# First layer of a graph network: the running sums of a block's last two tiles made by TensorE in PSUM

**Profiler page.** How to read it: one execution, slowest core, us unless ns; L and a number is a source line. 1 busy time by engine, 2 the same in 40 slices (tenths; PEclk the granted TensorE clock), 3 DMA queues, 4 the chain that set the end, 5 groups by cost and what they waited for, 6 DMA issues and landing times. The chain is left out here.

```text
span 11052.6 us, 166045 instructions
## 1 busy us (share of the span) xinstructions
PE 9244.5 (84%) x41310; PEld 6675.2 (60%) x41310; DVE 9264.0 (84%) x14779; ACT 8261.0 (75%) x16314; POOL 7022.7 (64%) x6233
## 2 busy tenths in 40 slices
PE   5888888888888349997997588888799979988997
PEld 2333333333333137776886577778788768877886
DVE  8999999999999888884555699999478857876776
ACT  4888888888888238885886488888488858866885
POOL 3444444446556537776776777776377767776776
PEclk8888888788888579998998799999799989998998
DMA  3445545455545448886996211111599969987995
GB/s 124 184 184 185 189 184 187 183 190 186 187 180 186 161 165 307 301 298 201 287 286 186 53 46 46 45 46 37 160 328 328 300 221 327 326 264 259 328 327 185
DMA packets 756893, 2256.63 MB, mean 204 GB/s; under 512 B 278665, under 2 KB 426782, under 8 KB 679934
## 3 DMA queue, kind: packets, MB, share of 16 engines
q10 hardware_dynamic: 161280, 1027.68, 25.8%
q1 hardware_dynamic: 395150, 984.91, 25.5%
q0 software_dynamic: 200304, 242.20, 9.6%
HBM read 1321.84 MB, written 932.33 MB: 204 GB/s over the span
## 5 line engine op out<-in xcount | busy, mean ns | idle before, releaser
L617 POOL DMA_INDIRECT h<-in_x,idx x1568 | 1670.3, 1065 | 1732.5 <-DVE PX L759 933.2
L707 ACT ACTIVATE PX<-PX,h 128x16 f32<-128x16 f32 x12544 | 2528.6, 295 | 6.4
L2088 PE MATMUL PS<-mhr,lhs 128*128 128x392 f32 x6272 | 1253.2, 356 | 195.5 <-DVE lhs L2252 195.4
L2055 POOL DMA_INDIRECT myg<-node_table,mix x784 | 1132.9, 1445 | 401.8 <-issue 235.2
L654 PE MATMUL PS<-M,minus_ident 128*128 128x512 f32 x1568 | 1128.0, 841 | 282.9 <-DVE M L743 282.6
L2151 ACT ACTIVATE mhr<-mhb 128x1568 fp32r<-128x1568 bf16 x784 | 1141.9, 1505 | 281.8 <-DVE mhb L2242 239.6
L2088 PEld LDWEIGHTS PS<-mhr,lhs 128*128 128x128 f32 x6272 | 1147.2, 193 | 277.3 <-ACT mhr L2151 218.0
L1568 PEld LDWEIGHTS PS<-every_weight,dstf 128*128 128x128 f32 x8960 | 1216.4, 191 | 134.4 <-DVE dstf L1700 36.0
L1568 PE MATMUL PS<-every_weight,dstf 128*128 128x144 f32 (+1 forms) x8960 | 1245.8, 282 | 24.4 <-DVE dstf L1700 24.0
L642 PE MATMUL PS<-waug,efT 17*128 17x256 f32 x6272 | 985.6, 443 | 147.0 <-DVE e L719 116.6
L642 PEld LDWEIGHTS PS<-waug,efT 17*128 17x128 f32 x6272 | 655.3, 206 | 734.2 <-issue 374.6
(11 more groups left out here) (441 smaller groups left out, 20662.3 us busy)
## 6 DMA issues: line engine op xcount, KB each, us to landing
softmax_maxima<-M SPq DMA_DIRECT2D x196, 1024.0 KB, 4.0
softmax_denominators<-ST SPq DMA_DIRECT2D x196, 1024.0 KB
softmax_numerators<-ST SPq DMA_DIRECT2D x196, 1024.0 KB
one_hot_rows_of_sources<-r0hb ACTq DMA_DIRECT2D x224, 896.0 KB
r1hb<-one_hot_rows_of_sources ACTq DMA_DIRECT2D x224, 896.0 KB
c0hb<-one_hot_rows_of_sources ACTq DMA_DIRECT2D x224, 896.0 KB
c1hb<-one_hot_rows_of_sources ACTq DMA_DIRECT2D x224, 896.0 KB
c2hb<-one_hot_rows_of_sources ACTq DMA_DIRECT2D x224, 896.0 KB
```

What stands on the lines that cost most here:

```text
L617: PO.indirect_dma_start(h[b.k][:, q, :], None, io["x"], bass.IndirectOffsetOnAxis(ap=idx[b.k][:, q:q + 1], axis=0))\
L707: act = S.activation(PX[b.k][:, 1, t, D * i:D * i + D], PX[b.k][:, 0, t, D * i:D * i + D], ACT.Copy, scale=h[b.k][:, t, i:i + 1])
L2055: PO.indirect_dma_start(yg[b.k][:, q, :], None, table8, bass.IndirectOffsetOnAxis(ap=ix[b.k][:, q:q + 1], axis=0)).then_inc(m_g[b.k], 16)
L2088: mm = PE.matmul(PS[:, 6 + k, 0:A7 // 2], lhs[(G * b.k + q) % 2][:, 2 * two + r, part, :], hr[(2 * G * b.k + j) % 4][:, r, k * A7 // 2:(k ...
```

**Timings so far.**

- median of three runs: 11046.39 us (11045.09 to 11049.04)
- span of the profiled execution: 11052.6 us
- first layer, 276 to 3600 us: VectorE busy: 3301.56 of 3324 us
- the same: TensorE, ScalarE busy: 2774.72, 2755.38 us
- the same: granted clock of TensorE: 0.82

**Task.**

```python
w_m = (efeat @ W_msg + b_msg).reshape(E, in_f, -1)
w_a = (efeat @ W_attn + b_attn).reshape(E, in_f, -1)
h_src = feat[src][:, :, None]
e1 = w_m * h_src
e2 = w_a * h_src
seg_max = jax.ops.segment_max(e2, dst, num_segments=N)
ex = jnp.exp(e2 - seg_max[dst])
denom = jax.ops.segment_sum(ex, dst, num_segments=N)
attn = ex / denom[dst]
ft = jax.ops.segment_sum(e1 * attn, dst, num_segments=N)
return ft.sum(axis=1)
```

**Modification.**

- VectorE makes sums of tiles 0 to 5 alone. For tiles 6 and 7 TensorE adds the products (times the identity) and the sum of the tile before (times a diagonal of the flags) in one PSUM bank, and ScalarE copies the bank to SBUF. ScalarE also makes the two diagonals of a block.
- These sums take two PSUM banks (6 and 7). The difference `below` keeps two, 4 and 5, which serve first tiles 4 to 7 and then tiles 0 to 3: the logits of tiles 0 to 3 are put back only when the first exponential has read the banks.
- VectorE's share of the product by the source features grows from four tiles to five and ScalarE's falls from four to three. It moves, as does the first half of the messages, from the turn of `c` to that of `a`.
- The logits have two buffers, the sums two where they had four. The order of every engine is written anew.

The diff, cut to its core (what it takes away stands in the kernel above):

```diff
-        ST = [sb(f"ST{k}", [CH, 2, TB0, C2], F32, L) for k in range(U0)]
+        ST = [sb(f"ST{k}", [CH, 2, TB0, C2], F32, L) for k in TWO]
         minus = sb("minus_ident", [128, 128], F32, L)
-        e2 = sb("e2", [CH, TB0, C2], F32, L)
+        e2 = [sb(f"e2{k}", [CH, TB0, C2], F32, L) for k in TWO]
         PX = [sb(f"PX{k}", [CH, 2, TB0, C2], F32, L) for k in range(U0)]
         wa = PS[0:CH, 0:2, :].rearrange("p b (t c) -> p (b t) c", c=C2)
         wm = PS[0:CH, 2:4, :].rearrange("p b (t c) -> p (b t) c", c=C2)
-        below = PS[0:CH, 4:8, :].rearrange("p b (t c) -> p (b t) c", c=C2)
+        below = PS[0:CH, 4:6, :].rearrange("p b (t c) -> p (b t) c", c=C2)
+        FIRST = 6
+        ON_PE = TB0 - FIRST
+        chained = [[sb(f"keep_diag{k}{q}", [CH, CH], F32, L) for q in range(ON_PE)] for k in TWO]
...
-        OWN = 4
+        OWN = 5
+        l_dg, l_ps, l_sp = sem("l_dg"), sem("l_ps"), sem("l_sp")
...
+        def sum_ps(q):
+            return PS[0:CH, 6 + (q - FIRST) % 2, :]
+        def summed(b):
+            return (l_sp, b.count(ON_PE, ON_PE)) if ON_PE else (l_s, b.count(TB0, TB0))
...
             def put_back(b, n):
                 PE.wait_ge(l_e2, b.count(2, 1 + n // 2))
...
+                if n > 1:
+                    if due(m := b.on(-1).count(3, 2)):
+                        PE.wait_ge(l_ex, m)
+                else:
+                    PE.wait_ge(l_ex, b.count(3, 1))
+                PE.matmul(PS[0:CH, 4 + n % 2, :], ident[:, :], e2[b.k % 2][:, 2 * n:2 * n + 2, :], start=True, stop=False)
             def less_maxima(b, n):
                 PE.wait_ge(l_bw, b.count(TB0 - 1, TB0 - 1 - 2 * n))
...
+                mm = PE.matmul(PS[0:CH, 4 + n % 2, :], minus[:, :], M[b.k % 2][:, 2 * n:2 * n + 2, :], start=False, stop=True)
                 if n % 2 == 0:
                     mm.then_inc(l_le, 1)
...
+            def add_products(b, q):
+                PE.wait_ge(l_p, b.count(2, 2))
+                if due(n := b.count(ON_PE, q - FIRST - 1)):
+                    PE.wait_ge(l_sp, n)
+                PE.matmul(sum_ps(q), ident[:, :], PX[b.k][:, :, q, :], start=True, stop=False)
+            def add_sums(b, q):
+                PE.wait_ge(l_dg, b.count(1, 1))
+                if q == FIRST:
+                    PE.wait_ge(l_s, b.count(FIRST, FIRST))
+                else:
+                    PE.wait_ge(l_sp, b.count(ON_PE, q - FIRST))
+                PE.matmul(sum_ps(q), chained[b.k % 2][q - FIRST][:, :], ST[b.k % 2][:, :, q - 1, :],
+                          start=False, stop=True).then_inc(l_ps, 1)
+            def steps(b, a, c):
+                tiles = list(range(FIRST, TB0)) if c else []
+                if c:
+                    weigh_messages(c, 1)
                 if a:
                     less_maxima(a, 3)
...
+                if b:
+                    weigh_logits(b, 0)
                 if a:
                     less_maxima(a, 2)
+                    put_back(a, 1)
+                    put_back(a, 0)
+                    weigh_messages(a, 0)
                     less_maxima(a, 1)
+                if tiles:
+                    add_products(c, FIRST)
+                if a:
                     less_maxima(a, 0)
...
+                if tiles:
+                    add_sums(c, FIRST)
+                if b:
+                    weigh_logits(b, 1)
+                for q in tiles[1:]:
+                    add_products(c, q)
+                    add_sums(c, q)
+                if b:
+                    put_back(b, 3)
+                    put_back(b, 2)
+            def body(b):
+                steps(b, b.on(-1) if b.on(-1).exists() else None, b.on(-2) if b.on(-2).exists() else None)
             def last(b):
...
+                steps(None, b, b.on(-1))
+                steps(None, None, b)
+                PE.wait_ge(*summed(b))
                 search_tensor()
...
+            loop(PE, body, NB0, TB0, last=last, u=U0)
...
         def l0_scalar():
+            def diagonals(b):
+                if not ON_PE:
+                    return
+                S.wait_ge(l_fl[b.k], b.slot(16, 16))
+                for q in range(FIRST, TB0):
+                    act = S.activation(chained[b.k % 2][q - FIRST][:, :], ident[0:CH, 0:CH], ACT.Copy, scale=flb[b.k][:, q, 1:2])
+                act.then_inc(l_dg, 1)
             def exp_half(b, half):
                 S.wait_ge(l_le, b.count(2, 2 - half))
...
+                if due(summed(b.on(-U0))[1]):
+                    S.wait_ge(*summed(b.on(-U0)))
+                S.activation(PX[b.k][:, 0, 4 * half:4 * half + 4, :], below[:, :, :], ACT.Exp).then_inc(l_ex, 1)
+            def exp_factor(b):
+                S.wait_ge(l_a, b.count(1, 1))
+                S.activation(cf[b.k % 2][:, :], cf[b.k % 2][:, :], ACT.Exp).then_inc(l_ex, 1)
+            def by_source(b, n):
+                t, half = OWN + n // 2, n % 2
+                if n == 0:
+                    S.wait_ge(l_ex, b.count(3, 1))
+                for i in range(8 * half, 8 * half + 8):
+                    act = S.activation(PX[b.k][:, 1, t, D * i:D * i + D], PX[b.k][:, 0, t, D * i:D * i + D], ACT.Copy,
+                                       scale=h[b.k][:, t, i:i + 1])
+                if n == 2 * (TB0 - OWN) - 1:
+                    act.then_inc(l_x, 1)
+            def take_sums(b, q):
+                S.wait_ge(l_ps, b.count(ON_PE, q - FIRST + 1))
+                if due(n := (b2 := b.on(-2)).slot(32, 32)):
+                    S.wait_ge(l_st[b2.k], n)
+                S.activation(ST[b.k % 2][:, :, q, :], sum_ps(q).rearrange("p (a c) -> p a c", a=2), ACT.Copy).then_inc(l_sp, 1)
+            def steps(a, c):
+                tiles = list(range(FIRST, TB0)) if c else []
+                pieces = 2 * (TB0 - OWN)
+                if a:
+                    diagonals(a)
+                    exp_half(a, 1)
+                    for n in range(2):
+                        by_source(a, n)
+                    exp_half(a, 0)
+                    exp_factor(a)
+                n = 2
+                for q in tiles:
+                    take_sums(c, q)
+                    if a and n < pieces:
+                        by_source(a, n)
+                        n += 1
+                if a:
+                    for n in range(n, pieces):
+                        by_source(a, n)
+            def body(a):
+                steps(a, a.on(-1) if a.on(-1).exists() else None)
+            loop(S, body, NB0, TB0, last=lambda a: steps(None, a), u=U0)
...
             def exp_by_source(b):
                 P = PX[b.k]
-                V.wait_ge(l_ex, b.count(3, 3))
...
+                V.wait_ge(l_ex, b.count(3, 2))
...
             def carried(b):
-                if due(n := b.slot(32, 0)):
-                    V.wait_ge(l_st[b.k], n)
+                if due(n := (b2 := b.on(-2)).slot(32, 32)):
+                    V.wait_ge(l_st[b2.k], n)
                 V.wait_ge(l_ex, b.count(3, 3))
...
+                if due(summed(b.on(-1))[1]):
+                    V.wait_ge(*summed(b.on(-1)))
+                V.tensor_tensor(ST[b.k % 2][:, :, 0, :], ST[1 - b.k % 2][:, :, TB0 - 1, :],
                                 bc(cf[b.k % 2][:, :], 2, 1), ALU.mult).then_inc(l_q, 1)
...
+            def steps(b, a, c):
                 if a:
                     backward(a, 0)
                 if c:
                     carried(c)
+                for n in range(1, TB0 - 1):
+                    if a:
+                        backward(a, n)
+                    if c and n == 3:
+                        messages(c, 1)
+                    elif c and (q := n - (n > 3) - 1) < FIRST:
+                        sum_step(c, q)
                 if c:
+                    for q in range(TB0 - 3, FIRST):
+                        sum_step(c, q)
+                if b:
+                    logits(b, 0)
+                    forward(b, 0)
                 if a:
                     factor(a)
+                if b:
+                    forward(b, 1)
+                if a:
+                    exp_by_source(a)
+                if b:
+                    forward(b, 2)
+                    logits(b, 1)
+                    forward(b, 3)
+                    forward(b, 4)
+                if a:
+                    messages(a, 0)
+                if b:
+                    for q in range(5, TB0):
+                        forward(b, q)
+            def body(b):
+                steps(b, b.on(-1) if b.on(-1).exists() else None, b.on(-2) if b.on(-2).exists() else None)
                 if isinstance(b.i, int) and b.i == NB0 // U0 - SEARCH_VECTOR_TAIL and b.k == 0:
                     search_vector()
                 if isinstance(b.i, int) and b.i == NB0 // U0 - 1 and b.k == U0 - 1:
                     count_in_blocks()
...
```

(106 more changed lines are left out.)

**Estimate beforehand.** VectorE bounds the first layer: 18.08 - 1.44 + 0.27 + 0.65 = 17.56 us a block, plus 9.1 - 7.5 gives about 19.2, or 20.1 at clock 0.9. 2 us more, 196 times: 11430 us, 8 in 10 between 11190 and 11690.

**After the run.** Slower: a run takes 4.7% more time than it did.

The changed kernel takes 11570.15 us (median of 4 runs, 11555.95 to 11573.52) against 11047.72 us of the kernel before in the same runs. The ratio is 1.047, with a 95% interval of 1.0455 to 1.0485. That is 522 us more.

The account below looks back on a forecast made before the run.

Parts of the forecast that it names:

- the chain would be longer than VectorE's work beside it: First layer, each block: 9.1 us from subtraction of the maxima to second exponential, against some 7.5 us of VectorE's work.
- some 7.5 us of VectorE's work behind the fourth backward step: First layer, each block: VectorE's work up to the product by the sources, subtracted from the 9.1 us row.
- VectorE without waits: First layer: 18.08 us a block, less 1.44 for two sum steps, plus 0.27 and 0.65, makes 17.56 us.
- The clock was forecast near 0.9: TensorE in the first layer: clock near 0.9, over the 0.8 of before, giving a block of 20.1 us.
- The full clock's part: First layer at TensorE's full clock: a block of about 19.2 us, 1.1 us more than before.
- the low clock's part: First layer: some 7 us of TensorE's work doubles, a block taking 26 us; 0.9 us in the mean.
- The low end of the range: Whole program: 11190 us, said to be the full clock throughout.
- the additional matmuls would raise the clock: TensorE: four more wide matmuls a block keep it busier, clock near 0.9 over the 0.8 of before.
- The way to the other side: First layer: VectorE's 7.5 us outlasts the row, block 17.56 us, program 10944 us; chance of over 0.2% faster 0.13.

**Why the prediction was right in its direction and range, and wrong in steps.**

The main cause: VectorE's product by the source features now has to wait in every block for the second exponential of the same turn, and this hangs on a row of matmuls in TensorE's fixed order (the chain: a subtraction of the maxima, the first exponential, two pairs of logits put back, message weights, a subtraction, the products of tile 6, the last subtraction, the second exponential). VectorE stands there for 584.0 us in 196 blocks, more than the 498 us by which the layer grew; before the change it did not wait there at all. With the same matmuls in another order, the message weights and TensorE's sums moved behind the last subtraction (and one piece of ScalarE's multiplication ahead of its copies), the kernel took 11053.13 us, as long as before the change (ratio 1.0005). With the product put back in the next turn, and those matmuls out of the chain as well, the wait was gone and the kernel took 11004.42 us.

- That the chain would be longer than VectorE's work beside it, and the kernel slower for it, was right: 11570.15 us, forecast 11430 us.
- The step that failed at the full clock is the term for VectorE's work beside the chain, "some 7.5 us of VectorE's work behind the fourth backward step". The subtraction for tiles 4 and 5, with which the chain begins, counts three backward steps, not four: in the trace it starts at 1417.12 us, 0.67 us after the start of the third (1416.45). From there to the product (1426.39) the chain takes 9.27 us, forecast 9.1, and VectorE's work beside it 9.27 - 0.61 = 8.66 us, as it waits for only 0.61 us. So a block at the full clock takes 18.57 us, where 19.2 us were forecast.
- VectorE without waits was put at 17.56 us a block; in the mean it is 20.76 - 2.98 = 17.78 us, and 18.57 - 0.61 = 17.96 us in the full-clock block of the rows.
- The clock was forecast near 0.9, and it is 0.88 over the layer. But a single mean hides what it does: a block at 1.00 takes 18.57 us, and one at 0.72 takes 24.65 us, with a wait of 6.73 us. The mean block came to 20.76 us, where 20.1 us were forecast: 2.56 us more than before, not 2 us. The full clock's part of this was sized too large (1.1 us over the block of before, measured 0.49) and the low clock's part too small (0.9 us in the mean, measured 20.76 - 18.57 = 2.19), though the low block itself, put at 26 us, took less. The two errors offset each other in part, so that the forecast came as near as 140 us is partly luck.
- The low end of the range, 11190 us, was called the full clock throughout; the forecast's own block of 19.2 us gives 196 times 1.1 us more than before, some 11260 us. With the measured 18.57 us it would be some 11140 us (an estimate), below the range.
- That the additional matmuls would raise the clock was right, and worth more than was thought. With the sums back on VectorE and no matmuls for them on TensorE the clock fell to 0.64 and the kernel took 12151.25 us; with four matmuls that compute nothing in their place it took 11757.85 us. So in this order the four matmuls are worth 393 us as mere work for TensorE; the real sums, which also relieve VectorE, bring 188 us more, at 11570.15 us. Together they do not make good what the new order costs.
- The way to the other side, a chain shorter than VectorE's work and 10944 us, is the direction in which the kernel goes once the chain is out of the way: 11004.42 us with the product in the next turn, 0.4% below the kernel before.

The clock weighs so much here because at the low clock the chain is longer and VectorE waits for it: 6.73 us in the low block, 0.61 us in the full one. That the wait lowers the clock in turn is not shown: TensorE is idle for 24.65 - 21.99 = 2.66 us of the low block and for 18.57 - 16.03 = 2.54 us of the full one. The Trainium skill says in "TensorE: Matmul & The Clock Gate", section "What's actually happening", that "the default state is throttled, and activity releases the throttle". The runs agree in direction, with 0.64 without the four matmuls, 0.84 with stand-ins, 0.88 with the sums and 0.94 with one matmul more in each block. The number of matmuls is not all, since the same ones in another order also had 0.94. The same page of the Trainium skill, under "A second HAM failure mode: psum-queue depth-cycling", tells of a kernel that goes through PSUM banks in each iteration, in which the clock swings between its levels while TensorE idles for short spells between groups of matmuls. The trace has both, with neighbouring blocks at 0.72 and 1.00 and an idle spell ahead of the puts back of 1.19 us in the one and 1.11 us in the other. As the spells are alike in both blocks, the trace does not show that they bring the swing about.

Open: what part the two PSUM banks of the difference have, apart from the order. The kernel with TensorE's order changed and the one with the product in the next turn kept two banks and were no slower than before, so the banks alone do not cause the loss; four banks for the difference beside the sums in PSUM were not tried. Open as well is what makes the clock fall in one block and not in the next.

**To carry to other kernels.**

Before an operation of the busiest engine is moved ahead of the others' slack, count the whole row of work that now stands between its input and it, in the order of each engine's queue: what does not feed it (here two pieces of TensorE's work, the message weights and the sums) belongs behind. Where TensorE is on such a chain, cost it at both clock levels, block by block; a mean clock gives neither the short nor the long block. And work taken from TensorE can cost time, where its clock falls with it: here to 0.64, against 0.84 with stand-ins, and 393 us.

**What was not expected of the hardware.**

- One matmul more in each block, with a result that is overwritten, made the program 287 us faster (11570.15 to 11282.73 us), with the layer's clock at 0.94 instead of 0.88.
- Without the four matmuls of the sums the mean clock was 0.64 in each of two neighbouring blocks, both near 24 us long, where the changed kernel had neighbours at 0.72 and 1.00.
